# More places for adjacency halves at the start, and a new order of the last head steps, in a two-hop graph attention kernel

### What does this kernel compute?

```python
h = relu(layernorm(x))
feat_1, feat_2 = h @ a[:F], h @ a[F:]
e = leaky_relu(feat_1 + feat_2.T, 0.2)
U = softmax(where(adj > 0, e, -9e15), axis=1)
prop_u = U @ h
rowsum = sum(U * 0.5 * U, axis=1)
feat = soft_threshold(mix(h, prop_u, rowsum))
pu = U @ feat
return x + mix(feat, pu, rowsum, h0)
```

### Which lines change?

Sixteen halves, not ten, are issued ahead of the second part of `feat_1`. More places exist at the start: two spare tiles (`feat_own` and the packed-mask tile `pk`, each used twice) and four groups of the space in which x lies, once its group has been transposed, dotted and copied. So twelve halves have a place without any edge operation, and from half 20 on a half waits, as before, for the edge operation six halves back. Tiles 6 and 7 get their dot products on TensorE and tiles 60 and 61 on VectorE. Two compares of chunk 0 go ahead of the copy of the dot products, the mask of chunk 0 ahead of the values, the mean of h from VectorE to GpSimd, the edge operation of half 3 and the compare of chunk 2 on ScalarE earlier, and the values' steps shift against the chunks.

```diff
 ADJ_SLOTS = 6
-EARLY = ADJ_SLOTS + 4
+EARLY = 16
 XG = 8
 VALUE_TILES = [(0, 4), (4, 8)] + [(t, t + XG) for t in range(XG, T, XG)]
-PAIR_TILES = [t for t in range(0, T, 2) if t % 4 == 0 or (t % 16 == 14 and t < T - XG)]
+PAIR_TILES = [t for t in range(0, T, 2) if (t % 4 == 0 and t < T - 4) or (t % 16 == 14 and t < T - XG) or t == 6]
 PAIRS = len(PAIR_TILES)
...
     return 2 * sum(1 for d in DOT_TILES if d < t)
+def half_place(i):
+    if i < 2 or 12 <= i < 14:
+        return "spare", i % 2, i // 12
+    if i < 8:
+        return "ring", i - 2, 0
+    if i < 12:
+        return "x", i - 8, 0
+    return "ring", (i - 14) % ADJ_SLOTS, (i - 14) // ADJ_SLOTS + 1
 def chunk(c):
...
         half_neg = small[:, 48:48 + XG]
+        spare = [feat_own[:, :, :].rearrange("p t f -> p (t f)"),
+                 pk[:, :, :, :].rearrange("p s b x -> p (s b x)").bitcast(F32)]
         o_sb = edge[:, :, :].rearrange("p s c -> p (s c)").bitcast(F32)[:, 0:2 * UT * FO].rearrange(
...
             return rows.rearrange("p (t f) -> p t f", f=F)[:, i:i + n, :]
+        def half_of(i):
+            kind, slot, _ = half_place(i)
+            if kind == "ring":
+                return adjb[:, slot, :]
+            if kind == "x":
+                return x_low[:, slot * XG * F:(slot + 1) * XG * F]
+            return spare[slot]
         def spread(numbers, tiles):
...
             def load_half(i):
-                if i >= ADJ_SLOTS:
-                    sp.wait_ge(S["edge_done"], i - ADJ_SLOTS + 1)
-                sp.dma_start(adjb[:, i % ADJ_SLOTS, :], adj[i // 2, :, i % 2 * (CH // 2):(i % 2 + 1) * (CH // 2)])\
-                    .then_inc(adj_in[i % ADJ_SLOTS], 16)
+                kind, slot, _ = half_place(i)
+                if kind == "x":
+                    sp.wait_ge(S["tr_done"], pairs_to((slot + 1) * XG))
+                    sp.wait_ge(S["vdots_done"], dots_to((slot + 1) * XG))
+                    sp.wait_ge(S["own_done"], slot + 1)
+                elif i >= 12:
+                    sp.wait_ge(S["edge_done"], i - 11 if i < 14 + ADJ_SLOTS else i - ADJ_SLOTS + 1)
+                sp.dma_start(half_of(i), adj[i // 2, :, i % 2 * (CH // 2):(i % 2 + 1) * (CH // 2)])\
+                    .then_inc(adj_in[kind, slot], 16)
             def load_adj(c):
...
             sp.dma_start(f1_dram[0:IT], f1t[0:IT]).then_inc(S["f1_out"], 16)
+            load_half(4)
+            load_half(5)
             sp.wait_ge(S["f1_out"], 16)
             load_f1row(0)
-            for i in range(4, EARLY):
+            for i in range(6, EARLY):
                 load_half(i)
...
                 if c == 0:
-                    act.wait_ge(S["f_first"], 3)
+                    act.wait_ge(S["f_first"], 4)
                 if c == 2:
...
                 c = i // 2
-                act.wait_ge(adj_in[i % ADJ_SLOTS], 16 * (i // ADJ_SLOTS + 1))
-                act.activation(edge[:, c % 2, i % 2 * (CH // 2):(i % 2 + 1) * (CH // 2)],
-                               adjb[:, i % ADJ_SLOTS, :], ACT.Relu, scale=CLASS_SCALE).then_inc(S["edge_done"], 1)
+                kind, slot, use = half_place(i)
+                act.wait_ge(adj_in[kind, slot], 16 * (use + 1))
+                act.activation(edge[:, c % 2, i % 2 * (CH // 2):(i % 2 + 1) * (CH // 2)], half_of(i), ACT.Relu, scale=CLASS_SCALE).then_inc(S["edge_done"], 1)
             for g in range(NXG):
...
             edge_half(2)
+            edge_half(3)
             copy_f1(2, T)
...
             high(1)
-            lower(1)
-            edge_half(3)
-            act.wait_ge(S["z_done"], 3)
-            act.activation(p, p, ACT.Exp).then_inc(S["exp_done"], 1)
-            act.activation(pp, pp, ACT.Exp).then_inc(S["exp_done"], 1)
-            high(2)
+            class_edge(2)
             def take_sums(b, half):
...
             b_out = 0
-            for c in range(NCH1):
-                if c >= 2:
-                    act.wait_ge(S["mask_done"], 2 * (c - 1))
-                    edge_half(2 * c)
-                    if c == block_end(b_out) + 1:
-                        take_sums(b_out, 1)
-                    edge_half(2 * c + 1)
-                if 2 <= c + 1 < NCH1:
+            for c in range(2, NCH1):
+                act.wait_ge(S["mask_done"], 2 * (c - 1))
+                edge_half(2 * c)
+                if c == 2:
+                    lower(1)
+                if c == block_end(b_out) + 1:
+                    take_sums(b_out, 1)
+                edge_half(2 * c + 1)
+                if c == 2:
+                    high(2)
+                if c + 1 < NCH1:
                     class_edge(c + 1)
+                if c == 3:
+                    act.wait_ge(S["z_done"], 3)
+                    act.activation(p, p, ACT.Exp).then_inc(S["exp_done"], 1)
+                    act.activation(pp, pp, ACT.Exp).then_inc(S["exp_done"], 1)
                 if c == block_end(b_out):
...
                 if g == 2:
-                    dve.wait_ge(S["dots_done"], 2)
-                    dve.tensor_copy(f12_4[:, 0:2], f_first).then_inc(S["f_first"], 1)
+                    dve.wait_ge(S["dots_done"], pairs_to(XG))
+                    dve.tensor_copy(f12_4[:, 0:2], f_first[:, 0:2]).then_inc(S["f_first"], 1)
+                    dve.tensor_copy(f12[:, 6:8, :], f_first[:, 2]).then_inc(S["f_first"], 1)
                     dve.wait_ge(S["vdots_done"], dots_to(XG))
-                    dve.wait_ge(S["f_first"], 1)
+                    dve.wait_ge(S["f_first"], 2)
                     dve.tensor_scalar(thr[:, 0:XG], f2[:, 0:XG], -1.0, None, ALU.mult).then_inc(S["f_first"], 1)
                     dots(t)
-            dve.wait_ge(S["dots_done"], PAIRS)
-            dve.tensor_copy(f12_4[:, 2:], f_ps[:, 2:]).then_inc(S["f_sb"], 1)
-            dve.tensor_copy(f12_16[:, 0:3], f_more[:, 0:3]).then_inc(S["f_sb"], 1)
-            dve.wait_ge(S["vdots_done"], dots_to(T))
             def coefficients():
...
             chain = S["gm_chain"]
+            dve.wait_ge(S["f_first"], 3)
+            compare(0, range(0, 2))
+            dve.wait_ge(S["dots_done"], PAIRS)
+            dve.tensor_copy(f12_4[:, 2:15], f_ps[:, 2:15]).then_inc(S["f_sb"], 1)
+            dve.tensor_copy(f12_16[:, 0:3], f_more[:, 0:3]).then_inc(S["f_sb"], 1)
+            dve.wait_ge(S["vdots_done"], dots_to(T))
             dve.wait_ge(S["f_sb"], 2)
-            dve.wait_ge(S["f_first"], 2)
             then(dve.reduce_max(gmp, f2, AX.X), chain, 1)
-            compare(0, range(0, 1))
+            compare(0, range(2, 3))
             dve.wait_ge(S["gm_ps"], 1)
             then(dve.reduce_max(gm1, acc[0:1, 7, 0:P], AX.X), chain, 2)
-            compare(0, range(1, 2))
+            compare(1, range(0, 1))
             dve.wait_ge(S["gm_ps"], 2)
             then(dve.tensor_scalar(ngmax_a, ngmax, ALPHA, None, ALU.mult), chain, 4)
+            mask1(0)
             dve.tensor_scalar(thr[:, XG:T], f2[:, XG:T], -1.0, None, ALU.mult).then_inc(S["q_done"], 1)
             dve.tensor_scalar(big[:, XG:T], f2[:, XG:T], CLASS_SCALE, None, ALU.mult).then_inc(S["q_done"], 1)
-            compare(0, range(2, 3))
             dve.wait_ge(S["exp_done"], 2)
...
             value(0)
-            mask1(0)
+            mask2(0)
             rest(0)
             value(1)
-            mask2(0)
-            dve.wait_ge(S["sum_done"], NXG)
-            dve.reduce_sum(h_mean[:, :], t1[:, :, :].rearrange("p t f -> p f t"), AX.X).then_inc(S["h_red"], 1)
-            rest(1)
-            compare(1, range(1))
             dve.wait_ge(S["h_sum"], 1)
...
             mask2(1)
+            rest(1)
             dve.tensor_scalar(q2, q, HOP2_M, None, ALU.mult).then_inc(S["q2_done"], 1)
             dve.tensor_scalar(q2p, qp, HOP2_M, None, ALU.mult).then_inc(S["q2_done"], 1)
+            compare(2, range(JG))
             value(2)
             b_out = 0
-            for c in range(NCH1):
-                ahead = range(chunk(c + 1)[4]) if 2 <= c + 1 < NCH1 else range(0)
-                if c >= 2:
-                    mask1(c)
+            for c in range(2, NCH1):
+                ahead = range(chunk(c + 1)[4]) if c + 1 < NCH1 else range(0)
+                mask1(c)
+                if c == 2:
+                    rest(2)
                 compare(c + 1, ahead[:1])
-                if c >= 2:
-                    mask2(c)
+                mask2(c)
+                if c == 2:
+                    value(3)
                 compare(c + 1, ahead[1:])
...
                     dot_pair(u - 3)
-                if u == 6:
-                    pe.wait_ge(S["f_first"], 2)
+                if u == 7:
+                    pe.wait_ge(S["f_first"], 3)
                     pe.transpose(acc[0:IT, 5, 0:P], f1[:, 0:IT], ident[:, :]).then_inc(S["f1_ps"], 1)
...
             pe.wait_ge(S["gm_chain"], 4)
+            pe.wait_ge(S["h_red"], 1)
+            pe.matmul(acc[:, 4, 0:FO], ones[:, :], h_mean[:, :], start=True, stop=True).then_inc(S["h_sum"], 1)
```

(19 more changed lines are left out.)

### Where does the old version spend its time?

How to read it: one execution, slowest core, us unless ns; L and a number is a source line. 1 busy time by engine, 2 the same in 40 slices (tenths; PEclk the granted TensorE clock), 3 DMA queues, 4 the chain that set the end, 5 groups by cost and what they waited for, 6 DMA issues and landing times.

```text
span 1057.2 us, 31435 instructions; the slowest of 8 cores (1049.1 to 1057.2 us)
## 1 busy us (share of the span) xinstructions
PE 830.9 (79%) x12525; PEld 811.5 (77%) x12525; DVE 862.8 (82%) x1413; ACT 757.0 (72%) x719; POOL 515.6 (49%) x616
## 2 busy tenths in 40 slices
PE   2875677857766776667786979889896989999886
PEld 2775677757666766667786978889896989999786
DVE  6978999788679768977999798878886869694776
ACT  3776899877867787779778787978786877940001
POOL 2430000590067016602573848585767647485765
PEclk9998899979898889898999999999999989999999
DMA  9744999999999999999999999999999999931131
GB/s 289 258 160 147 312 340 343 318 330 343 343 327 335 332 344 316 343 332 336 322 332 306 319 300 328 324 328 324 336 321 296 327 305 325 303 115 52 37 96 51
DMA packets 50631, 298.54 MB, mean 282 GB/s; under 512 B 5878, under 2 KB 9014, under 8 KB 16822
## 3 DMA queue, kind: packets, MB, share of 16 engines
q1 hardware_dynamic: 50486, 296.54, 85.2%
HBM read 289.41 MB, written 7.11 MB: 280 GB/s over the span
## 4 chain that ended last, share of the span: by engine, by line
DMA 36%; PE 21%; DVE 17%; ACT 13%; issue 10%; POOL 3%; DVEq 0%; ACTq 0%; SPq 0%; POOLq 0%
DMA adjb<-adj 35%; ACT edge L470 9%; PE acc L907 5%; PE acc L909 5%; PE acc L936 5%; PE acc L934 5%; DVE m L719 4%; DVE m L713 4%; DVE cmp L704 3%; DVE um L797 1%; PE acc L882 1%; ACT cmp L463 1%; DMA w<-x 1%; ACT w L513 1%; DVE sums L763 1%
## 5 line engine op out<-in xcount | busy, mean ns | idle before, releaser
L934 PE MATMUL acc<-w,m 128*128 128x132 f16 x4096 | 544.2, 230 | 177.6 <-DVE m L719 171.8
L934 PEld LDWEIGHTS acc<-w,m 128*128 128x128 fp8e4 x4096 | 427.7, 105 | 191.3 <-issue 191.2
L470 ACT ACTIVATE edge<-adjb 128x2048 uint8<-128x2048 f32 x256 | 483.5, 1906 | 119.9 <-DMA adjb<-adj 119.3
L936 PE MATMUL acc<-w,m 128*128 128x132 f16 x4096 | 544.6, 233 | 4.0 <-issue 4.0
L936 PEld LDWEIGHTS acc<-w,m 128*128 128x128 fp8e4 x4096 | 417.6, 102 | 4.2 <-issue 4.2
L704 DVE TENSOR_SCALAR cmp<-f1row,nodes 128x512 uint8<-128x512 f32 (+1 forms) x512 | 348.1, 721 | 0.3 <-DVE small L727 0.2
L713 DVE SCALAR_TENSOR_TENSOR m<-cmp,edge 128x1024 uint32<-128x1024 uint32 x128 | 168.2, 1314 | 126.4 <-ACT edge L470 92.0
L463 ACT ACTIVATE cmp<-f1row,nodes 128x512 uint8<-128x512 f32 (+1 forms) x256 | 197.0, 819 | 34.9 <-DVE m L719 34.9
L719 DVE SCALAR_TENSOR_TENSOR m<-edge,m 128x1024 uint32<-128x1024 uint32 x128 | 172.1, 1344 | 0.2
L1032 POOL TENSOR_TENSOR sums<-sums,low 128x528 f32<-128x528 f32 (+1 forms) x12 | 20.5, 1711 | 287.1 <-ACT low L543 285.5
L909 PE MATMUL acc<-w,m 128*128 128x128 f16 x1360 | 158.2, 220 | 0.0
(11 more groups left out here) (146 smaller groups left out, 858.0 us busy)
## 6 DMA issues: line engine op xcount, KB each, us to landing
adjb<-adj SPq DMA_DIRECT2D x256, 1024.0 KB, 16.9
w<-x SPq DMA_DIRECT2D x7, 1024.0 KB, 17.6
mask_scratch<-pk SPq DMA_DIRECT2D x23, 256.0 KB, 20.4
pk<-mask_scratch SPq DMA_DIRECT2D x23, 256.0 KB, 2.8
f1row<-f_scratch SPq DMA_DIRECT2D x4, 512.0 KB, 10.3
f1row<-f_scratch SPq DMA_DIRECT2D x8, 256.0 KB, 17.9
w<-x SPq DMA_DIRECT2D x2, 512.0 KB, 4.6
xh<-x_own SPq DMA_DIRECT2D x8, 128.0 KB, 12.2
```

The costliest lines, as they stand in the source:

```text
L470: act.activation(edge[:, c % 2, i % 2 * (CH // 2):(i % 2 + 1) * (CH // 2)], adjb[:, i % ADJ_SLOTS, :], ACT.Relu, scale=CLASS_SCALE).then_i ...
L934: pe.matmul(acc[:, i, 0:2 * W], m1[:, c % 2, cs].bitcast(F8), w1[:, j, 0, :], start=first, stop=False, skip_group_check=True)
L936: last = pe.matmul(acc[:, i, 2 * W:4 * W], m2[:, c % 2, cs].bitcast(F8), w1[:, j, 1, :], start=False, stop=final, skip_group_check=True)
```

### How long did it take before?

| | |
|---|---|
| median of 3 runs | 1057.9 us (1057.07 to 1059.98) |
| profiled execution | 1058.73 us, span of its slowest core 1057.2 us |
| busy, share of the span | PE 79%, DVE 82%, ACT 72%, POOL 49% |
| moved by DMA | 298.54 MB, mean 282 GB/s |
| chain that ended last | DMA 36%, PE 21%, DVE 17%, ACT 13%, issue 10%, POOL 3% |
| of it, DMA adjb<-adj | 35% |
| adjacency transfers | 256 of 1024 KB, 16.9 us from issue to landing (median) |

### What was expected?

From about 104 us adjacency transfers race the mask engines, with transfers setting the pace between 300 and 500 us. The head's 6 us plus 3 us from an emptier queue gave 9 us: 1057.9 - 9 = 1049 us, range 1041 to 1056 us.

### Faster or slower?

Run time stayed within half a per cent, down by 0.44%.

| | before | after |
|---|---|---|
| median | 1058.95 us (1055.1 to 1067.08, 18 runs) | 1053.93 us (1051.57 to 1059.05, 18 runs) |
| ratio | | 0.9956, 95% interval 0.9944 to 0.9969 |
| profiled execution | 1058.73 us | 1059.05 us |
| chain that ended last | DMA 36%, ACT 13% | DMA 38%, ACT 14% |

The kernel became 0.44% faster, some 4.7 us of 1058.95 by the ratio and 5.0 us by the two medians. The profiled execution was the longest of the 18 after the change (its core 3 was late, 1057.5 us, the others 1045.2 to 1053.6 us), so its own time says nothing on the gain. Stages are therefore compared on core 0 of either trace and, where the text says so, by the median of the eight cores.

A forecast was written before the change was run, and what follows sets the result against it.

The forecast's parts named there:

- 6 us from the head: In the head, VectorE's 4.22 us idle stretch filled by compares, its 1.02 us reduction moved to GpSimd, plus small waits: about 6 us.
- 3 us from an emptier queue: Adjacency transfers still in flight: a half took 7.4 us from issue to landing, against an estimated 4.5 us: 3 us gained.
- 18 us of idle queue: Nearly idle queues, 60 to 100 us: six more halves, at most 6 MB at 344 GB/s, about 18 us, as a ceiling.
- dot products of two tiles could go to VectorE at the end at no net cost: Last pair of dot products moved to VectorE costs nothing net, as two others go to TensorE.
- a lead of the head passes through to the end: Transfers set the pace between 300 and 500 us, so a head lead should reach the end; matmul tail after 900 us unchanged.

### Why was the prediction right in its direction and about twice too large?

The main cause of the measured 4.7 us (ratio 0.9956, interval 0.9944 to 0.9969) is the new order of the head. It brings ScalarE's edge operation for chunk 16 from 180.1 to 176.4 us in the trace, 3.7 us. With the order alone, and no extra places, it begins at 176.5 us, and the kernel ran at 0.9974 of the time before (0.9959 to 0.9990). With the extra places alone it begins at 180.2 us, and the ratio was 0.9989 with an interval that includes 1. Forecast were 9 us of gain, 1049 us, as a sum of 6 us from the head and 3 us from an emptier queue.

- **That 18 us of idle queue are only a ceiling, as the mask engines can't take data faster: right.** The six additional halves were carried between 60 and 100 us, and half 19 landed 26 us earlier. From half 20 on each half waits for the edge operation six halves back. The queues were then busy at a share of only 0.31 from 100 to 120 us and 0.64 from 120 to 140 us, where they had been full. Over 60 to 180 us they idled 29 us before and 30 us after.
- **That the mask engines gain 6 us in the head, because VectorE's idle stretch of 4.22 us is filled and a reduction of 1.02 us leaves VectorE: the mechanism was right, the size was not.** The traces show 3.6 us at chunk 4 and behind. The step that failed is the idea that the filled time is saved whole. The change also drops a wait of GpSimd, and GpSimd's group copies and additions then ran beside VectorE's dot products: six of these took 5.89 us instead of 2.52 us, so that the copy of the dot products behind them began at 75.87 us, no earlier than the 75.36 us of before. What the head did gain came behind it, among it the reduction of 1.02 us that left VectorE, compares already done, and a wait for ScalarE's high parts of 1.67 us instead of 2.86 us. With GpSimd's wait put back the dot products take 0.42 us again, the copy begins at 72.67 us, chunk 16 comes 2.4 us earlier, and the ratio is 0.9932. With the wait back and without the extra places it is 0.9911, beside 0.9950 of the changed kernel on that chip. How the rest of the 6 us splits over the single steps wasn't tested.
- **That dot products of two tiles could go to VectorE at the end at no net cost: right in itself, but it missed the neighbour.** They are 4 x 0.35 us there and as much less in the first group (edge operation 0 begins 0.9 us earlier). With GpSimd's wait put back VectorE's last dot product ends at 71.1 us, as before the change. The forecast also missed what the move brings: TensorE, which had ended the idle stretch, is done with its dot products at 71.8 us instead of 75.3 us, and the copy can't begin before them. That the moved pair brought most of this is argued from the traces; no run puts it back alone. But at the end the four lie in the stretch in which GpSimd now works.
- **That an emptier queue gives 3 us more: this step failed.** The forecast set 7.4 us from issue to landing against an estimate of 4.5 us, which no trace shows. Six halves issued from 73.8 to 100.8 us in the changed kernel took 7.1 us (median on core 0), and the fastest half on any of its cores 4.9 us. Half 20 did land 6.1 us earlier with an issue only 3.7 us earlier, 2.4 us from the emptier queue. By half 28 it was 3.8 us and by half 40 3.0 us: the queue fills again while the mask engines are the limit, and in that phase nobody waits for a half. When the transfers become the limit, near 200 us, the six places are in the same use as before. Over 125 to 190 us a half took 9.5 us from issue to landing in the changed kernel and 9.8 us in the one before (medians on core 0). With the extra places alone chunk 16 came no earlier at all.
- **That a lead of the head passes through to the end: it fits, within the scatter.** 3.7 us at chunk 16 are 4.4 us at edge operation 128 (chunk 64) and 2.9 us at the end of the traces, whose single executions scatter by some us, and 4.7 us in the timings. Small coefficient work of VectorE moved behind chunk 17 gave 1.5 us at chunk 16 and a ratio of 0.9939.

On the contention the Trainium skill, in "SBUF — State Buffer", section "Who interferes with whom", says that a VectorE instruction with two SBUF inputs contends with a GpSimd instruction that reads SBUF. It calls the pair of ports that they share an exclusive lock. The dot product has two SBUF inputs and the GpSimd copies and additions read SBUF. The trace agrees: the longest dot product took 1.48 us, 1.06 us over its own 0.42 us, and ended at 72.34 us, 0.28 us behind the addition beside it (70.51 to 72.06 us); the one of 1.45 us ended at 65.68 us, again 0.28 us behind an addition (64.13 to 65.40 us). The addition from 70.51 us was itself slower, 1.55 us instead of the 1.27 us that it takes alone.

What stays open: whether the extra places are worth some 2 us either way. By the ratios the order alone gave 0.0026 of the 0.0044; the rest is either the places or scatter. The three pairs of kernels that differ in them alone have ratios of 0.9989 to 1, 0.9956 to 0.9974 and 0.9932 to 0.9911, each difference uncertain by 0.0013 to 0.0026, and in all three pairs the edge operation for chunk 16 begins at the same time within 0.2 us. The kernel with the lowest ratio of all, 0.9911, has no extra places. Open, too, is why GpSimd's wait lowered the ratio by 0.0063 where the places were absent and by 0.0024 where they were present, with the same 2.3 to 2.4 us at chunk 16.

### What carries over to other kernels?

- Loads further ahead fill an idle queue, but the idle time only moves to a later stretch if the engines behind are not waiting for data there. Look up who waits in the stretch right behind it; here nobody waited for a transfer between 100 and 190 us. With a ring, the first slot that again waits for its user gives the lead back.
- When work is moved into an idle stretch of VectorE or a wait of GpSimd is dropped, look at what GpSimd does in those microseconds. A wait that looks idle can be what keeps the two apart; 3.4 us were lost this way here, against an idle stretch of 4.22 us that was to be filled.
- Ask what ends an idle stretch before filling it. Here it was TensorE's last dot products, and they came earlier because a pair of them had been moved to VectorE and the head ran ahead.
- A change made of two parts is worth splitting: the small part of this one (the order) gave the gain, the large part (the places) none that could be measured.

### What did the runs show of the hardware?

- VectorE's dot product of two SBUF operands, 128x256 f32, takes 0.42 us alone. Beside GpSimd six of them took 0.53 to 1.48 us in the changed kernel, with the same six values on all eight cores within 0.02 us.
- GpSimd is stretched as well: with the wait put back its copy of 128x512 took 0.94 and 1.14 us instead of 0.61 us, and its addition 1.47 and 1.49 us instead of 1.27 us, while VectorE compared and masked.
- A 1 MB half landed 4.9 us after its issue at the least in the changed kernel (all cores), and 9.5 us after it in the phase from 125 to 190 us (median on core 0).
